# A Mamba layer with LayerNorm and a feed-forward layer: LayerNorm's negated mean, its variance plus epsilon and the convolution's carried columns move from VectorE to ScalarE, and the table of places is set anew

## The chip, the cores and the metric

The kernel runs on one core of one Trainium2 chip. The metric is the device time of one execution in microseconds (us). Before the change the median of three runs is 1082.27 us (1079.97 to 1092.38).

## The reference

The input is 4 sequences of 1024 rows with 256 values each. All is float32.

```python
xz = x @ in_proj_w.T;  x_, z = split(xz)                 # 512 channels each
xc = silu(depthwise_conv(x_, 4 taps) + conv_b)           # u
dt_low, B, C = split(u @ x_proj_w.T)                     # 16, 16, 16
delta = softplus(dt_low @ dt_proj_w.T + 2 * dt_proj_b)
state = exp(delta * A) * state + delta * B * u           # a scan over time, 16 states a channel
y = (sum over states of state * C + u * D) * silu(z)
x = layernorm(x + y @ out_proj_w.T)
x = layernorm(x + relu(x @ w1 + b1) @ w2 + b2)
# layernorm(x) = (x - mean) / sqrt(var + 1e-5), over the 256 values of a row
```

## The kernel before, in words

The rows are worked in 8 **units** of 512 time steps (a half sequence each). The channels lie on the partitions, 4 blocks of 128. Unit s is walked in 64 **slots** q. Two slots make one **step** t: one of the 16 states for two channel blocks, so a unit has 32 steps, 16 for each **half** (two blocks of channels); the last unit's halves are halves of the time instead, with instructions half as long. In a step

- SyncE (SP) loads the row of B (`bbc`, ring of 4) and of C (`cbc`, ring of 4) from DRAM, broadcast over the partitions;
- GpSimd (POOL) makes `dbu` = delta*u*B for both blocks in one instruction (ring of 3);
- ScalarE (ACT) makes `dA` = exp(delta*A), one instruction a slot, in PSUM (ring of 3);
- VectorE (DVE) scans, one instruction a slot (L718, in the last unit two of half the length, L711). In the even states from 0 to 12 the scan goes to `h`, and POOL multiplies by C (`gg`, L433, behind the dbu of two steps later); in the nine others it stays in PSUM and DVE multiplies by C (`gd`, L746 or L740);
- TensorE (PE) turns `gg` and `gd` and adds them into `y`.

All else of a unit is laid between these instructions by a table of places: each constant at the top of the file gives, for one kind of work and one engine, the slots in which that engine issues it. The work of the next unit's front (input product `X`, convolution `CONV`/`CV`/`U`, `XD`, `DT`, `LN`, `DELTA`, `DU`) lies in the slots of the unit before. The work behind the scan (`EV`, `YT`, `GATE`, `O`, LayerNorm 1, transposes `T`, the feed-forward layer `F1`, `F2`, LayerNorm 2, `OUT`) lies in the slots of the unit after, counted on beyond 64 for the second one. A group w, p is unit w's 256 rows of part p. For the last three groups the places are those of the first part, moved by the three numbers of `SHIFTS`. The engines' queues are in order: an instruction that waits for a semaphore holds all that is issued behind it on that engine. Semaphores say when something may start; the places only say the order on each engine.

LayerNorm of a group before the change: DVE takes `bn_stats` (L663) of each row block, `bn_aggr` (L667, L668) of both, waits for the second, then writes `nm` = -mean (L669) and `rs` = var + eps (L670), 128x2 each. POOL raises `rs` to -1/2 (L440, L443). ACT multiplies nm by rs (L462, L463) and normalizes the rows (L467). SP writes the rows out (L381).

At the start of each unit DVE puts the 3 columns ahead of the convolution's input `xs`: zeros for a new sequence (L681), or a copy of the last 3 columns of the unit before (L683, units 1, 3, 5 and 7).

## Time and profile before

| | |
|---|---|
| median of 3 runs | 1082.27 us |
| the profiled execution | 1082.01 us, of it span 1080.1 us |
| DVE busy | 982.5 us (91%) |
| POOL busy | 921.4 us (85%) |
| PE busy | 911.0 us (84%) |
| ACT busy | 712.4 us (66%) |

The span is the time from the first to the last instruction; 1.9 us of the execution lie outside it. Busy is the time in which an engine has an instruction under way, waits inside an instruction among it. Idle time of an engine is put down to what released the instruction that ended it.

### The profile page before, as it was taken

To read this page: it belongs to the slowest core of one execution; us is meant where nothing else is said; L and a number is where in the kernel's file an instruction comes from. 1 tells how busy PE (TensorE), PEld (TensorE's weight loads), DVE (VectorE), ACT (ScalarE), POOL (GpSimd) and SP (SyncE) were. 2 spreads that over 40 slices of the span, in tenths; PEclk is the share of its full clock that TensorE was granted. 3 is DMA by queue.
4 is the path that set the end of the run, shared out by engine and by line. 5 is a ranking of instruction groups with operands and counts; after the bars stand their busy time and mean duration, and the time that the engine had idled before them with its cause. 6 is when DMAs were issued, how large, how long until landed. Compare 5 with 4: busy or idle time off the path is not lost. (4 is left out here: it accounts for less than half of the span.)

```text
span 1080.1 us, 14588 instructions
## 1 busy us (share of the span) xinstructions
PE 911.0 (84%) x4416; PEld 647.2 (60%) x4416; DVE 982.5 (91%) x1421; ACT 712.4 (66%) x1362; POOL 921.4 (85%) x446
## 2 busy tenths in 40 slices
PE   7496648988899989988899989988889987769976
PEld 3143445667656765656756766667746665647865
DVE  0379999999999999999999999999999999999950
ACT  2764665668756786568746877568746787567733
POOL 2199999989989999989989989988989899989820
PEclk9798779999999999999999989999999999789998
DMA  6234544535434445444345454445344443222200
GB/s 209 71 114 169 167 145 139 172 124 175 141 128 151 159 153 160 151 144 160 140 129 170 137 175 130 161 149 169 120 145 135 151 162 110 63 73 73 66 14 26
DMA packets 87581, 143.97 MB, mean 133 GB/s; under 512 B 11088, under 2 KB 24912, under 8 KB 87504
## 3 DMA queue, kind: packets, MB, share of 16 engines
q1 hardware_dynamic: 87504, 143.05, 41.3%
q8 instruction: 35, 0.57, 0.2%
q14 instruction: 42, 0.34, 0.1%
HBM read 138.30 MB, written 4.72 MB: 132 GB/s over the span
## 5 line engine op out<-in xcount | busy, mean ns | idle before, releaser
L420 POOL TENSOR_TENSOR dbu<-du,bbc 128x1024 f32<-128x1024 f32 x224 | 525.2, 2366 | 0.1
L513 ACT ACTIVATE dA<-delta,A 128x512 f32<-128x512 f32 x448 | 300.2, 686 | 106.0 <-DVE gd L746 73.7
L433 POOL TENSOR_TENSOR gg<-h,cbc 128x1024 f32<-128x1024 f32 x112 | 264.7, 2363 | 62.6 <-DVE h L718 50.5
L823 PE MATMUL y<-ident,gd 128*128 128x128 f32 x1152 | 168.7, 284 | 54.9 <-DVE gd L746 47.3
L823 PEld LDWEIGHTS y<-ident,gd 128*128 128x128 f32 x1152 | 136.2, 145 | 88.9 <-DVE gd L746 64.5
L718 DVE TENSOR_TENSOR_SCAN dA<-dA,dbu 128x512 f32<-128x512 f32 x144 | 170.2, 1210 | 3.4 <-POOL dbu L420 2.4
L746 DVE TENSOR_TENSOR gd<-dA,cbc 128x512 f32<-128x512 f32 x252 | 164.7, 675 | 0.0
L718 DVE TENSOR_TENSOR_SCAN h<-dA,dbu 128x512 f32<-128x512 f32 x112 | 132.2, 1205 | 6.3 <-POOL dbu L420 4.8
L718 DVE TENSOR_TENSOR_SCAN dA<-dA,state,dbu 128x512 f32<-128x512 f32 x108 | 134.5, 1270 | 0.1
L812 PE MATMUL pb<-x1T,w 128*128 128x256 f32 x416 | 112.7, 419 | 21.4 <-ACT x1b L633 11.5
L823 PE MATMUL y<-ident,gg 128*128 128x128 f32 x896 | 118.9, 277 | 0.0
L823 PEld LDWEIGHTS y<-ident,gg 128*128 128x128 f32 x896 | 105.9, 143 | 20.6 <-issue 17.5
L812 PEld LDWEIGHTS pb<-x1T,w 128*128 128x128 f32 x416 | 82.1, 206 | 51.4 <-issue 19.3
L812 PE MATMUL pb<-w,hid 128*128 128x256 f32 x480 | 110.0, 379 | 0.9 <-ACT hid L639 0.9
L718 DVE TENSOR_TENSOR_SCAN h<-dA,state,dbu 128x512 f32<-128x512 f32 x84 | 104.5, 1267 | 2.2 <-ACT dA L513 2.0
L812 PEld LDWEIGHTS pb<-w,hid 128*128 128x128 f32 x480 | 89.2, 190 | 18.0 <-ACT hid L639 3.9
L812 PE MATMUL pc<-xz,winT 128*128 128x512 f32 x120 | 61.4, 636 | 25.6 <-DVE zg L779 12.6
L414 POOL TENSOR_TENSOR dbu<-du,bbc 128x1024 f32<-128x1024 f32 x32 | 74.9, 2361 | 1.2 <-DVE dA L711 1.1
L447 POOL TENSOR_TENSOR du<-delta,u 128x512 f32<-128x512 f32 x32 | 41.0, 1285 | 38.8 <-DVE delta L774 38.8
L506 ACT ACTIVATE dA<-delta,A 128x256 f32<-128x256 f32 x128 | 54.4, 465 | 22.4 <-DVE gd L740 17.9
L639 ACT ACTIVATE hid<-pb,b 128x256 f32<-128x256 f32 x104 | 43.3, 467 | 38.5 <-PE pb L812 38.5
L812 PE MATMUL pa<-xs,diagW 128*128 128x512 f32 x120 | 59.3, 630 | 6.7 <-ACT xs L543 6.7
(149 smaller groups left out, 1372.1 us busy)
## 6 DMA issues: line engine op xcount, KB each, us to landing
bbc<-bc_rows SPq DMA_DIRECT2D x224, 256.0 KB, 3.7
cbc<-bc_rows SPq DMA_DIRECT2D x224, 256.0 KB, 3.4
xT<-in_xT SPq DMA_DIRECT2D x8, 512.0 KB, 5.5
xz<-in_xT SPq DMA_DIRECT2D x8, 512.0 KB, 5.0
out<-y SPq DMA_DIRECT2D x16, 256.0 KB, 3.7
bbc<-bc_rows SPq DMA_DIRECT2D x32, 128.0 KB, 3.0
cbc<-bc_rows SPq DMA_DIRECT2D x32, 128.0 KB, 2.9
w<-in_w SPq DMA_DIRECT2D x2, 1024.0 KB, 8.0
```

The lines of the kernel that those rows point to most:

```text
L414: nc.gpsimd.tensor_tensor(dbu[:, t % DB_RING, :].rearrange("p (a l) -> p a l", a=KT), du[:, at:at + 2, :, half * HL:(half + 1) * HL].rearr ...
L420: nc.gpsimd.tensor_tensor(dbu[:, t % DB_RING, :].rearrange("p (a l) -> p a l", a=2), du[:, slot_of(s, 2 * half)], bbc[:, t % B_RING, :].un ...
L433: nc.gpsimd.tensor_tensor(gg[:, j % GG_RING, :].rearrange("p (a l) -> p a l", a=parts), h[:, j % H_RING, :].rearrange("p (a l) -> p a l", ...
L447: nc.gpsimd.tensor_tensor(du[:, at, c % 2, :], delta[:, at, c % 2, :], u[:, at, c % 2, :], ALU.mult).then_inc(s_du, 1)
L506: step = nc.scalar.activation(dA[:, i % DA_RING, a * HL:(a + 1) * HL], delta[:, slot_of(s, k), a, half * HL:(half + 1) * HL], ACT.Exp, sca ...
L513: nc.scalar.activation(dA[:, i % DA_RING, :], delta[:, slot_of(s, k), b, :], ACT.Exp, scale=A[:, k, n:n + 1]).then_inc(s_da, 1)
L639: nc.scalar.activation(hid[:, 2 * f + a, :], f1_bank(w, p, f)[:, a * PW:(a + 1) * PW], ACT.Relu, bias=b1[:, 2 * f + a:2 * f + a + 1]).then ...
L718: nc.vector.tensor_tensor_scan(out, a0, d0, 0.0 if first else state[:, KT * n + k:KT * n + k + 1], ALU.mult, ALU.add).then_inc(s_scan, 1)
L746: nc.vector.tensor_tensor(gd[:, j % GD_RING, :], dA[:, i % DA_RING, :], cbc[:, t % C_RING, :], ALU.mult).then_inc(s_cd, 1)
L812: return nc.tensor.matmul(out, lhsT, rhs, start=start, stop=stop)
L823: step = nc.tensor.matmul(y[:, at[0], at[1]:at[1] + P], src[:, a * width + tb * P:a * width + (tb + 1) * P], ident[:], start=fresh, stop=T ...
```

## The change

1. `nm` and `rs` are made by ACT in a new function `moments` (a Copy with scale -1 and an Identity with eps as its bias, 128x2 each), at places of their own (`M1_ACT`, `LAST_M1_ACT`, `M2_ACT`). DVE issues only the two bn_aggr, without the wait between them. POOL's power now waits for ACT's `s_eps1` or `s_eps2`.
2. The carried columns of `xs` are copied by ACT ahead of the unit's first `xs` block; DVE keeps the zeros.
3. `eps` is a new constant made by POOL at the start, and the softplus steps count on other semaphores.
4. The places are set anew.

```diff
-UD_ACT, OPEN_PE, EV_ACT = (-7, -5), 5, (36, 36)
-O_PE, R1_DVE, POW1_GP, N1_ACT = ((12, 12), (18, 18)), ((16, 18), (22, 23)), (21, 31), ((21, 22, 22), (31, 39, 39))
-F2_PE, R2_DVE = ((34, 35, 35, 36), (55, 55, 55, 58)), ((41, 49), (64, 68))
-POW2_GP, N2_ACT, OUT_SP = (55, 76), ((58, 59, 59), (80, 80, 87)), (64, 109)
-SHIFTS = (16, -34, -1)
+UD_ACT, OPEN_PE, EV_ACT = (-21, 0), 5, (39, 39)
+O_PE, R1_DVE, POW1_GP, N1_ACT = ((13, 14), (17, 18)), ((16, 17), (24, 31)), (23, 38), ((23, 24, 24), (42, 42, 43))
+F2_PE, R2_DVE = ((34, 36, 36, 36), (51, 51, 53, 55)), ((41, 45), (71, 82))
+POW2_GP, N2_ACT, OUT_SP = (51, 91), ((54, 58, 58), (103, 112, 120)), (55, 119)
+M1_ACT, LAST_M1_ACT, M2_ACT = (19, 35), (-8, 25), (47, 83)
+SHIFTS = (18, -30, 5)
...
+            def moments(mv, nm, rs, s_eps):
+
+                nc.scalar.activation(nm, mv[:, :, 0], ACT.Copy, scale=-1.0)
+                nc.scalar.activation(rs, mv[:, :, 1], ACT.Identity, bias=eps[:, 0:1]).then_inc(s_eps, 1)
+
...
                     for v, c in due(s, q, X_ACT, first=FIRST_X_ACT):
+                        if c == 0 and v % 2:
+                            act.wait_ge(s_cp, KT * v)
+                            nc.scalar.activation(xs[:, :, 0:HALO], xs[:, :, L:L + HALO], ACT.Copy).then_inc(s_halo, 1)
...
+                    for w, p, _ in due_rows(s, q, single(M1_ACT), single(LAST_M1_ACT)):
+                        act.wait_ge(s_var1, 2 * (2 * w + p + 1))
+                        moments(mv1[:, p], nm1[:, p], rs1[:, p], s_eps1)
...
-            def row_moments(stats, mv, nm, rs, s_var):
-
-                nc.vector.bn_aggr(mv[:, 0, :], stats[:, 0, :])
-                link(nc.vector.bn_aggr(mv[:, 1, :], stats[:, 1, :]))
-                nc.vector.tensor_scalar(nm, mv[:, :, 0], -1.0, None, ALU.mult)
-                nc.vector.tensor_scalar(rs, mv[:, :, 1], EPS, None, ALU.add).then_inc(s_var, 1)
+            def row_moments(stats, mv, s_var):
+
+                for t in range(2):
+                    nc.vector.bn_aggr(mv[:, t, :], stats[:, t, :]).then_inc(s_var, 1)
...
-                    else:
-                        nc.vector.tensor_copy(xs[:, :, 0:HALO], xs[:, :, L:L + HALO]).then_inc(s_halo, 1)
```

**The order on VectorE**, in unit 1, where the first group of unit 0 has its first LayerNorm. Before (L718 is the scan, L746 the product with C, L755 makes `u`):

```order
L663 BN_STATS stats<-x 128x6 x2
L718 SCALAR_TENSOR_TENSOR h<-dA,state,dbu 128x512
L755 SCALAR_TENSOR_TENSOR u<-pa,cv 128x512
L718 SCALAR_TENSOR_TENSOR dA<-dA,state,dbu 128x512
L667 BN_AGGR mv<-stats 128x2
L668 BN_AGGR mv<-stats 128x2
L669 TENSOR_SCALAR nm<-mv 128x2
L670 TENSOR_SCALAR rs<-mv 128x2
L718 SCALAR_TENSOR_TENSOR dA<-dA,state,dbu 128x512
L746 TENSOR_TENSOR gd<-dA,cbc 128x512 x2
```

The same place now:

```order
L675 BN_STATS stats<-x 128x6 x2
L725 SCALAR_TENSOR_TENSOR h<-dA,state,dbu 128x512
L680 BN_AGGR mv<-stats 128x2 x2
L725 SCALAR_TENSOR_TENSOR dA<-dA,state,dbu 128x512 x2
L753 TENSOR_TENSOR gd<-dA,cbc 128x512 x2
```

The two tensor_scalar are gone from DVE, and the bn_aggr stand one slot earlier.

**The order on SyncE's queue**, over the end of unit 2; the load that also waits for `s_rows` is the first row of B of unit 3 (its step 0). Before, with the output's write (L381) in slot 45:

```order
L381 DMA out<-y 128x2x256 [waits s_y2]
L347 DMA bbc<-bc_rows 128x512 [waits s_db]
L347 DMA cbc<-bc_rows 128x512 [waits s_cd]
...
L347 DMA bbc<-bc_rows 128x512 [waits s_db]
L347 DMA cbc<-bc_rows 128x512 [waits s_cg]
L347 DMA bbc<-bc_rows 128x512 [waits s_rows,s_db]
L347 DMA cbc<-bc_rows 128x512 [waits s_cd]
```

Now:

```order
L352 DMA cbc<-bc_rows 128x512 [waits s_cd]
L386 DMA out<-y 128x2x256 [waits s_y2] x2
L352 DMA bbc<-bc_rows 128x512 [waits s_db]
L352 DMA cbc<-bc_rows 128x512 [waits s_cg]
L352 DMA bbc<-bc_rows 128x512 [waits s_rows,s_db]
L352 DMA cbc<-bc_rows 128x512 [waits s_cd]
```

Both output writes of a unit now stand together, in slot 55, directly ahead of the load of B for step 31.

**The order on TensorE** at the end of the program: `pc<-x1T,w` and `pa<-x1T,w` are quarters of the feed-forward layer's first product for the last unit's first group, `pb<-w,hid` its second product, `y<-ident,gd` the last additions to y. Before:

```order
L812 MATMUL pc<-x1T,w 128x256 x4
L823 MATMUL y<-ident,gd 128x128 x4
L823 MATMUL y<-ident,gg 128x128 x8
L823 MATMUL y<-ident,gd 128x128 x4
L812 MATMUL pb<-w,hid 128x256 x4
L823 MATMUL y<-ident,gd 128x128 x4
L812 MATMUL pb<-w,hid 128x256 x4
L995 MATMUL pb<-ident,x1b 128x128 x2
L812 MATMUL pb<-w,hid 128x256 x4
L823 MATMUL y<-ident,gd 128x128 x4
L812 MATMUL pb<-w,hid 128x256 x4
```

Now:

```order
L830 MATMUL y<-ident,gd 128x128 x4
L819 MATMUL pa<-x1T,w 128x256 x4
L830 MATMUL y<-ident,gd 128x128 x8
L819 MATMUL pc<-x1T,w 128x256 x4
L819 MATMUL pb<-w,hid 128x256 x8
L1002 MATMUL pb<-ident,x1b 128x128 x2
```

The last quarter of the first product and the whole second product now stand behind the last additions to y. On ScalarE the rows there are now:

```order
L659 ACTIVATE hid<-pa,b 128x256 x2
L468 ACTIVATE nm<-mv 128x2
L469 ACTIVATE rs<-mv,eps 128x2
L659 ACTIVATE hid<-pc,b 128x256 x2
L659 ACTIVATE hid<-pa,b 128x256 x2
L659 ACTIVATE hid<-pc,b 128x256 x2
L532 ACTIVATE yT<-y 128x512 x2
```

The moments between the first two quarters of `hid` belong to the group before; DVE makes their bn_aggr behind its last `gd`.

## Rows read from the trace of the kernel before

**Rows 1.** The page's busy us, share and instructions by engine.

```profile
PE 911.0 (84%) x4416; PEld 647.2 (60%) x4416; DVE 982.5 (91%) x1421; ACT 712.4 (66%) x1362; POOL 921.4 (85%) x446
```

**Rows 2.** Windows: stretch, us, busy of PE, PEld, DVE, ACT, POOL, clock, DMA.

```profile
55.80:173.20 117.40, 81.07 (x341) 50.25 (x340) 110.46 (x153) 70.23 (x123) 111.56 (x51) 0.84 0.46 149
173.20:910.70 737.50, 663.00 (x3316) 475.62 (x3315) 730.90 (x997) 516.73 (x959) 686.21 (x325) 0.97 0.46 149
910.70:1035.40 124.70, 101.57 (x559) 83.38 (x558) 122.81 (x228) 82.20 (x206) 110.22 (x51) 0.92 0.24 69
```

**Rows 3.** Waits of POOL, 173.2 to 910.7: total us, times, longest.

```profile
POOL gg L433 <- DVE h L718: 46.0, 30, 3.0
```

**Rows 4.** Line L669 over the whole trace: ns minimum, median, maximum.

```profile
L669 DVE TENSOR_SCALAR nm<-mv x32: 169/1687/2294, 208.2 to 1074.8; 128x2 f32<-128x2 f32 x32
```

**Rows 5.** Timeline of POOL and of DVE near 333: start, us, instruction, idle before.

```profile
332.79 2.34 POOL L433 TENSOR_TENSOR gg<-h,cbc 128x1024 f32<-128x1024 f32 x1
...
332.86 2.29 DVE L669 TENSOR_SCALAR nm<-mv 128x2 f32<-128x2 f32 x1
335.07 0.15 DVE L670 TENSOR_SCALAR rs<-mv 128x2 f32<-128x2 f32 x1
```

**Rows 6.** Timeline of POOL and of DVE near 297, the carried columns.

```profile
295.32 4.66 POOL L420 TENSOR_TENSOR dbu<-du,bbc 128x1024 f32<-128x1024 f32 x2
...
297.01 3.00 DVE L683 COPY xs<-xs 128x12 f32<-128x12 f32 x1
...
302.98 2.35 POOL L433 TENSOR_TENSOR gg<-h,cbc 128x1024 f32<-128x1024 f32 x1 [3.00 <-DVE h L718]
```

**Rows 7.** Windows of line L669 alone: stretch, us, DVE busy.

```profile
173.20:910.70 737.50, 35.92 (x23) 0.97 0.46 149
910.70:1035.40 124.70, 5.14 (x5) 0.92 0.24 69
```

**Rows 8.** Windows of line L683 alone: stretch, us, DVE busy.

```profile
173.20:910.70 737.50, 9.54 (x3) 0.97 0.46 149
```

**Rows 9.** Timeline of POOL, a unit's later waits.

```profile
363.59 2.37 POOL L433 TENSOR_TENSOR gg<-h,cbc 128x1024 f32<-128x1024 f32 x1 [1.32 <-DVE h L718]
...
378.30 2.37 POOL L433 TENSOR_TENSOR gg<-h,cbc 128x1024 f32<-128x1024 f32 x1 [0.72 <-PE y L823]
```

**Rows 10.** Groups of ACT: line, operation, count, busy us, mean ns of one.

```profile
L488 ACT ACTIVATE state<-h 128x2 f32<-128x2 f32 x56 | 11.0, 197 | 16.6 <-DVE h L718 16.5
```

**Rows 11.** Timeline of SP's queue and POOL at the end of unit 3.

```profile
519.67 0.32 SPq L347 DMA_DIRECT2D bbc<-bc_rows  x1
...
522.55 2.38 POOL L433 TENSOR_TENSOR gg<-h,cbc 128x1024 f32<-128x1024 f32 x1
...
535.51 2.37 POOL L420 TENSOR_TENSOR dbu<-du,bbc 128x1024 f32<-128x1024 f32 x1
```

**Rows 12.** Timeline of ACT at the end of unit 3.

```profile
521.16 1.28 ACT L600 ACT_TABLE_LOAD   x1
...
527.30 1.30 ACT L513 ACTIVATE dA<-delta,A 128x512 f32<-128x512 f32 x2
...
531.42 1.07 ACT L467 ACTIVATE y<-y,nm,rs 128x256 f32<-128x256 f32 x2
```

**Rows 13.** The page's DMA issues: count, KB each, us to landing.

```profile
bbc<-bc_rows SPq DMA_DIRECT2D x224, 256.0 KB, 3.7
```

**Rows 14.** Timeline of DVE and of PE around the last scan.

```profile
1032.72 2.67 DVE L711 TENSOR_TENSOR_SCAN dA<-dA,state,dbu 128x256 f32<-128x256 f32 x4
1035.31 1.26 DVE L740 TENSOR_TENSOR gd<-dA,cbc 128x512 f32<-128x512 f32 x2
...
1034.07 1.89 PE L812 MATMUL pb<-w,hid 128*128 128x256 f32 x8
...
1042.37 0.38 PE L995 MATMUL pb<-ident,x1b 128*128 128x128 f32 x2
```

**Rows 15.** The page's group of `hid` on ACT: busy us, mean ns.

```profile
L639 ACT ACTIVATE hid<-pb,b 128x256 f32<-128x256 f32 x104 | 43.3, 467 | 38.5 <-PE pb L812 38.5
```

More of the change, by code:

```diff
@@ L34 @@
 POOL_STATES = (0, 2, 4, 6, 8, 10, 12)
-X_PE, X_ACT = (0, 0, 4, 15), (0, 2, 9, 18)
-CONV_PE, CV_ACT, U_DVE = (2, 2, 2, 2, 10, 11, 18, 18), (4, 5, 10, 10, 11, 15, 20, 20), (4, 11, 17, 21)
-XD_PE, XD_ACT = (20, 30), 31
-DT_PE, DT_ACT = (32, 34, 39, 43), (35, 35, 39, 39, 40, 40, 42, 42, 43, 44, 48, 51)
-DT_DVE, LN_ACT, DELTA_DVE = (38, 39, 39, 40, 47, 51, 52, 53), 55, (54, 54, 55, 55)
-DU_GP = (57, 59, 61, 63)
+X_PE, X_ACT = (0, 0, 4, 13), (1, 2, 9, 14)
+CONV_PE, CV_ACT, U_DVE = (2, 3, 3, 3, 8, 9, 16, 17), (4, 5, 9, 11, 12, 12, 19, 20), (4, 11, 13, 21)
+XD_PE, XD_ACT = (19, 28), 34
+DT_PE, DT_ACT = (32, 34, 39, 43), (35, 39, 39, 37, 39, 40, 43, 43, 44, 45, 49, 52)
+DT_DVE, LN_ACT, DELTA_DVE = (39, 40, 40, 41, 45, 49, 52, 53), 55, (54, 54, 55, 57)
+DU_GP = (57, 60, 63, 63)
 FIRST_X_PE, FIRST_X_ACT = (0, 1, 2, 3), (0, 1, 2, 3)
@@ L173, in build @@
         mhalf = sb("mhalf", [P, 2])
+        eps = sb("eps", [P, 1])
         ln1 = sb("ln1", [P, 1])
@@ L223, in build @@
         s_diag = sem("s_diag")
-        s_chain = sem("s_chain")
         s_ach = sem("s_ach")
@@ L237, in build @@
         s_t = sem("s_t")
+        s_te = sem("s_te")
         s_w = sem("s_w")
         s_ln = sem("s_ln")
+        s_fix = sem("s_fix")
         s_spv = sem("s_spv")
@@ L267, in build @@
         s_e2 = sem("s_e2")
+        s_eps1 = sem("s_eps1")
         s_rs1 = sem("s_rs1")
@@ L278, in build @@
         s_var2 = sem("s_var2")
+        s_eps2 = sem("s_eps2")
         s_rs2 = sem("s_rs2")
@@ L389, in _ @@
             nc.gpsimd.memset(mhalf[:], -0.5).then_inc(s_const, 1)
+            nc.gpsimd.memset(eps[:], EPS).then_inc(s_const, 1)
             gp.wait_ge(s_a, 1)
@@ L565, in _ @@
                         act.wait_ge(s_xd, v + 1)
-                        act.wait_ge(s_const, 4)
+                        act.wait_ge(s_const, 5)
                         if v:
@@ L587, in _ @@
                         elif part == 1:
-                            act.wait_ge(s_t, 3 * m + 2)
-                            nc.scalar.activation(t, t, ACT.Exp, scale=-1.0).then_inc(s_t, 1)
+                            act.wait_ge(s_t, 2 * m + 2)
+                            nc.scalar.activation(t, t, ACT.Exp, scale=-1.0).then_inc(s_te, 1)
                         else:
-                            act.wait_ge(s_t, 3 * m + 3)
+                            act.wait_ge(s_te, m + 1)
                             nc.scalar.activation(dt_bank(c), t, ACT.Identity, bias=one[:, 0:1]).then_inc(s_w, 1)
                     for v, _ in due(s, q, (LN_ACT,)):
-                        act.wait_ge(s_t, 3 * KT * (v + 1))
+                        act.wait_ge(s_te, KT * (v + 1))
                         for c in range(KT):
                             if c < 2:
-                                act.wait_ge(s_spv, 2 * (KT * v + c + 3))
+                                act.wait_ge(s_spv, KT * v + c + 3)
                             else:
@@ L613, in _ @@
                                              ACT.Copy).then_inc(s_e2, 1)
+                    for w, p, _ in due_rows(s, q, single(M1_ACT), single(LAST_M1_ACT)):
+                        act.wait_ge(s_var1, 2 * (2 * w + p + 1))
+                        moments(mv1[:, p], nm1[:, p], rs1[:, p], s_eps1)
+                    for w, p, _ in due_rows(s, q, single(M2_ACT)):
+                        act.wait_ge(s_var2, 2 * (2 * w + p + 1))
+                        moments(mv2[:, p], nm2[:, p], rs2[:, p], s_eps2)
                     for w, p, part in due_rows(s, q, N1_ACT, LAST_N1_ACT):
@@ L651, in _ @@
         def _(dve):
-            own = [0]
-            def link(ins):
-                own[0] += 1
-                ins.then_inc(s_chain, 1)
-                dve.wait_ge(s_chain, own[0])
             def row_stats(src, stats, s_st):
@@ L676, in _ @@
                 v = s + 1
-                if v < UNITS:
+                if v < UNITS and v % 2 == 0:
                     if v:
                         dve.wait_ge(s_cp, KT * v)
-                    if v % 2 == 0:
-                        nc.vector.memset(xs[:, :, 0:HALO], 0.0).then_inc(s_halo, 1)
-                    else:
-                        nc.vector.tensor_copy(xs[:, :, 0:HALO], xs[:, :, L:L + HALO]).then_inc(s_halo, 1)
+                    nc.vector.memset(xs[:, :, 0:HALO], 0.0).then_inc(s_halo, 1)
                 for q in range(QS):
@@ L828, in _ @@
             pe.wait_ge(s_load, LOADS)
-            pe.wait_ge(s_const, 3)
+            pe.wait_ge(s_const, 4)
             for s in range(-1, UNITS + 1):
```

36 lines of the change are left out of this document (18 added, 18 removed).

## The prediction, as it was put on record

> **What bounds the kernel now.** I first read the busy shares of the page [rows 1]: four engines over 65%, DVE first with 91%. Such a share mixes stages, so I read the windows next [rows 2]. Their borders are the starts of a unit's first `dbu` on POOL: unit 0; units 1 to 6, 737.5 us or 122.9 each; the last unit up to the last scan; and the tail. In units 1 to 6 DVE is busy 730.9 of 737.5 us: it bounds them. It is idle only 1.1 us a unit, whatever it waits for. POOL is busy 686.2 us, 114.4 a unit, and its idle time is nearly all one wait: `gg` for DVE's scan, 46.0 us in 30 waits [rows 3]. So POOL trails DVE, and it is second by only 7 us a unit.
>
> Then I looked at what DVE's busy time holds. `nm` writes two numbers a partition, yet its median is 1687 ns, its minimum 169 [rows 4]. The timeline shows why: `nm` starts at 332.86 while POOL's `gg` runs from 332.79 to 335.13, and ends at 335.15, some 20 ns behind it; `rs` right behind takes 0.15 us and adds 0.07 to the end [rows 5]. It is a wait for POOL that is counted as busy. The carried columns are worse: the copy starts at 297.01 while two `dbu` run back to back from 295.32 to 299.98, and it ends at 300.01; the next `gg` then idles 3.00 us for the scan that came late [rows 6].
>
> The Trainium skill names the mechanism ("SBUF — State Buffer", section "Who interferes with whom"): VectorE's two-port modes and GpSimd share a port pair, the one that issues first holds it for its whole instruction, the other fully blocks. The trace agrees for `nm`. It does not for the copy, which was issued before the second `dbu` and waited for that one too: by the page's rule alone this copy would cost about 0.7 us, the row says 3.0. The sum goes by the rows.
>
> **The change part by part.**
>
> *Taken off DVE.* In units 1 to 6: 23 `nm`, 35.9 us [rows 7]; 23 `rs` at 0.07 net, 1.7; three copies, 9.5 [rows 8]. Together 47.1 us, 7.9 a unit. DVE then has 730.9 - 47.1 = 683.8 us, 114.0 a unit, beside POOL's 114.4. The gain can't be 7.9, since POOL becomes as long. Floor of a unit: POOL's 114.4 with DVE's present idle 1.1, 115.5. Ceiling: unit 0 has no LayerNorm and no such stall but DVE's one long weight scaling, and it takes 117.4 with POOL busy 111.6, that is 5.8 over its busiest engine [rows 2]; 114.4 + 5.8 = 120.2.
>
> *What remains between them.* POOL's waits of 2 to 3 us follow an `nm` or the copy and go. Two kinds do not: the `gg` after the three own steps at the middle of a unit, where DVE has 2 scans and 2 products a step (1.32 us with no `nm` near), and the small one later in the unit (0.72) [rows 9]. I keep both: 2.0 us.
>
> *Added to ACT.* Two 128x2 activations a group; the nearest row has 197 ns for a 128x2 copy [rows 10], so 0.4 us a group, 1.6 a unit, 0.2 for the columns. ACT is busy 516.7 of 737.5 us, so this is hidden unless it holds up a `dA`. Each moments stands one to four slots behind its bn_aggr and behind the `dA` of its own slot, and ACT runs up to three slots ahead, so the wait is at most about one scan while DVE still has a full step to do: I cost it at nothing; without this cover it is 0.4 us for each of four, 1.6 a unit. POOL's powers stand 6 to 9 slots behind the bn_aggr, longer than before (3 to 8): nothing.
>
> *SP's queue.* The output writes move to slot 55, ahead of the load of B for step 31. They wait for the normalized rows, which ACT issues in slots 56 and 58, behind the Ln block. Before, that load was issued at 519.67 and its `dbu` began at 535.51 [rows 11]. Now: call L the start of ACT's table load for Ln (521.16). `dA` resumes at L + 6.1 and one takes 0.65 [rows 12]; with three `dA` and three normalizations of 0.5 to 0.6 the last rows stand at L + 9.7. SP then issues the write and the load at about L + 10.1, landing 3.7 us later [rows 13]: L + 13.8. POOL, from its `gg` of step 26 at 522.55 (L + 1.4, one scan behind L), has two products with C, two `dbu` and now two `du` ahead of that `dbu`, three before. A full instruction is 2.33 (4.66 for two [rows 6]), so a `du` is (535.51 - 522.55 - 4 x 2.33) / 3 = 1.21; now 4 x 2.33 + 2 x 1.21 = 11.7, and POOL is ready at L + 13.1 at the earliest. It waits about 0.7 us; with SP's issue time up to 1.0, I take 0.9 a unit. Lower bound 0, if POOL lags by a microsecond; upper bound 3.
>
> So a unit: 114.4 + 2.0 + 0.9 = 117.3, a gain of 5.6, six times 33.6 us.
>
> *The last unit* loses 5 `nm`, 5.1 us [rows 7], and 0.4 for `rs`: 5.5. POOL has 14 us of room there [rows 2], so it counts in full.
>
> *The tail.* Call E the last scan's end, 1035.39 before. PE had begun the second product of the first group's feed-forward at 1034.07, and ended at 1042.75, E + 7.4 [rows 14]. The rest of the tail, 37 us, hangs on that. Now ACT holds the second quarter of `hid` behind moments that wait for DVE's bn_aggr after the last `gd`: E + 1.26 + 0.25 for the bn_aggr, 0.4 for the moments, E + 1.9; that quarter of `hid` is two instructions of 0.47 [rows 15], E + 2.8; the last quarter of the first product needs its bank, 1.8, E + 4.6; its `hid`, E + 5.5; then the whole second product, four pieces of 1.73 to 1.89 and the additions, 7.6, E + 13.1. That is 5.7 us later. Two LayerNorms in the open cost two activations instead of DVE's pair, 0.3 us more each: 0.6. Together 6.3 us lost.
>
> Sum, against the profiled execution: span 1080.1 - 33.6 - 5.5 + 6.3 = 1047.3, and 1.9 outside it: **1049.2 us**. That execution took 1082.01, the median 1082.27, so nothing is to be corrected.
>
> **The rivals.**
>
> *A. The two engines lock step worse than I say, or PE does.* PE is busy 663.0 us in units 1 to 6, 110.5 a unit [rows 2]; in a unit of 117 that is 94%, and its queue waits in order for `gd`. Against it: its busy time includes waits inside a chain of matmuls, and POOL's wait for PE is seldom. A unit at the ceiling, 120.2: 2.7 x 6 = 16.2 saved; 1080.1 - 16.2 - 5.5 + 6.3 + 1.9 = 1066.6 us. Chance 0.15.
>
> *B. The balance is nearly perfect* and the load of step 31 comes in time, as the bn_aggr and statistics are now spread so that DVE's and POOL's sums never part by more than two steps' work. A unit at 115.5: 44.4 saved, 1038.4 us; with a tail that loses only half, 1035. Chance 0.16.
>
> *C. Slower.* SP's queue decides: if the normalized rows come so late (power, ACT's products with rs and Ln in one row) that the load of step 31 holds POOL by 10 us, a unit takes 124.4 and the time is 1080.1 + 9 - 5.5 + 6.3 + 1.9 = 1091.8. It decides from a wait of 8.5 us a unit on. Speaking for it: a new in-order wait ahead of a load in each unit. Against it: the sum above ends near 1. Chance 0.03.
>
> *D. It does nothing*: `nm`'s wait was only a place where DVE waited for POOL anyway, and returns as DVE waiting for `dbu`. Against it: POOL idles 51 us in these units [rows 2, 3]. A unit at 122: 1080 us. Chance 0.04.
>
> **How the numbers follow.** My own case (units of 116.5 to 118.8, 1042 to 1058) has 0.62. The range of 8 in 10 takes in B down to its 1035 and A up to 1067, beyond which lie C, D and the outer edges: 1035 to 1067. A measurement of this kernel tells about 1% from no change, 10.8 us. Faster by over 1% is below 1071.4: my case, A and B, less their edges, 0.91; within 1% (D, part of A) 0.06; slower 0.03.
>
> **What would show it.** Right: no DVE instruction of 128x2 above 0.3 us in the loop; DVE about 114 and POOL about 114.4 busy in a unit of about 117; POOL's waits for `h` down from 46 to about 12 us; POOL's `dbu` waiting for a DMA once a unit, near its end, about 1 us; and about 51 us from the last scan to the end. Wrong: waits of DVE for `dbu` or of `gg` for PE of several us a unit (A), none of POOL on a DMA (B), POOL held by 5 us or more at step 31 (C).

## The result, and the profile of the changed kernel

The changed kernel takes **1034.14 us** (median of 4 runs, 1032.61 to 1036.86). The kernel before, run beside it, took 1087.33 us (4 runs, 1079.97 to 1093.26). The ratio is 0.9517, with a 95% interval of 0.944 to 0.9594: 4 to 6% faster. The forecast was 1049.2 us with a range from 1035 to 1067, so the time lies 0.9 us below the range's lower end, at the size that rival B gave. The direction was right and so was the mechanism of the wait; the gain was larger than the sum. The profiled execution took 1036.86 us, 12.3 less than the sum; the other 2.7 us to the median are spread between executions.

The page of the changed kernel, its busy shares and the groups of `dbu` and `gg` on POOL:

```profile
PE 886.2 (86%) x4416; PEld 637.5 (62%) x4416; DVE 928.6 (90%) x1353; ACT 718.5 (69%) x1430; POOL 920.9 (89%) x447
...
L426 POOL TENSOR_TENSOR dbu<-du,bbc 128x1024 f32<-128x1024 f32 x224 | 526.6, 2374 | 5.3 <-DMA bbc<-bc_rows 2.9
...
L439 POOL TENSOR_TENSOR gg<-h,cbc 128x1024 f32<-128x1024 f32 x112 | 266.0, 2375 | 9.0 <-DVE h L725 5.7
```

DVE lost 53.9 us of busy time against [rows 1]; POOL kept its own. ACT gained 6.1 us.

The windows by stage, cut as in [rows 2]: unit 0, units 1 to 6, the last unit up to the last scan, the tail. The columns are the stretch, its us, the busy time of PE, PEld, DVE, ACT and POOL, the granted clock, the DMA share and GB/s.

```profile
57.13:172.30 115.17, 76.97 (x335) 49.07 (x334) 109.23 (x151) 67.31 (x118) 111.54 (x52) 0.84 0.48 154
172.30:866.40 694.10, 646.52 (x3328) 468.80 (x3326) 686.31 (x952) 522.99 (x1012) 685.75 (x325) 1.00 0.49 158
866.40:983.13 116.73, 91.25 (x530) 76.56 (x531) 116.23 (x217) 80.89 (x209) 110.11 (x51) 0.91 0.26 70
983.13:1034.90 51.77, 35.65 (x160) 28.96 (x158) 5.52 (x18) 17.03 (x46) 2.76 (x4) 0.91 0.05 16
```

The reader is to see two things. In units 1 to 6 DVE and POOL are now both busy for about 686 of 694.1 us, 114.4 and 114.3 a unit, as worked out. And a unit takes 115.7 us, not 117.3. The two profiled executions differ by 45.2 us of span:

| stretch | before | after | difference | by the sum |
|---|---|---|---|---|
| start to the first `dbu` | 55.8 | 57.1 | +1.3 | 0 |
| unit 0 | 117.4 | 115.2 | -2.2 | 0 |
| units 1 to 6 | 737.5 | 694.1 | -43.4 | -33.6 |
| last unit to the last scan | 124.7 | 116.7 | -8.0 | -5.5 |
| tail | 44.7 | 51.8 | +7.1 | +6.3 |

What is left of POOL's idle time in units 1 to 6 (the view of waits; total us, times, longest), to be held against [rows 3]:

```profile
POOL dbu L426 <- DMA bbc<-bc_rows: 2.9, 4, 1.3
POOL dbu L426 <- DVE dA L725: 2.3, 1, 2.3
POOL gg L439 <- DVE h L725: 2.3, 4, 0.9
```

The 46.0 us of `gg` for `h` are 2.3 us. The first two rows are one thing, and the one that the prediction's step on SP's queue foretold. Timelines of SP's queue and of POOL at the end of unit 3:

```profile
505.92 2.60 SPq L386 DMA_DIRECT2D out<-y  x2
508.57 0.47 SPq L352 DMA_DIRECT2D bbc<-bc_rows  x1
...
510.99 1.30 POOL L453 TENSOR_TENSOR du<-delta,u 128x512 f32<-128x512 f32 x1
513.23 2.36 POOL L426 TENSOR_TENSOR dbu<-du,bbc 128x1024 f32<-128x1024 f32 x1 [0.94 <-DMA bbc<-bc_rows]
```

SP stands behind the two output writes, the load of B for step 31 goes out at 508.57, and POOL waits for it. In unit 4 the row puts the wait down to DVE; the load of that place (the view of DMA issues over 624.90 to 625.44, the last number is us to landing) tells otherwise:

```profile
624.95 0.47 SPq L352 DMA_DIRECT2D bbc<-bc_rows  x1
...
630.25 2.37 POOL L426 TENSOR_TENSOR dbu<-du,bbc 128x1024 f32<-128x1024 f32 x1 [2.34 <-DVE dA L725]
```

```profile
bbc<-bc_rows SPq DMA_DIRECT2D x1, 256.0 KB, 5.2
```

Issued at 624.95 and landed 5.2 us later is 630.2, which is when `dbu` begins. So POOL's waits for that load are 0.3, 0.9, 2.3, 0.3 and 1.3 us in units 2 to 6 and none in unit 1: 5.2 us, 0.87 a unit.

The new activations on ACT and DVE's bn_aggr over the whole trace (ns minimum, median, maximum):

```profile
L468 ACT ACTIVATE nm<-mv x32: 190/203/209, 208.6 to 1029.5; 128x2 f32<-128x2 f32 x32
...
L469 ACT ACTIVATE rs<-mv,eps x32: 278/283/300, 208.7 to 1029.7; 128x2 f32<-128x2 f32 x32
...
L680 DVE BATCH_NORM_AGGREGATE mv<-stats x64: 143/151/182, 206.9 to 1029.4; 128x2 f32<-128x6 f32 x64
```

No DVE instruction of 128x2 is longer than 182 ns any more, against a median of 1687 in [rows 4].

The end of the last scan, on DVE, ACT and PE, to be held against [rows 14]:

```profile
983.03 1.27 DVE L747 TENSOR_TENSOR gd<-dA,cbc 128x512 f32<-128x512 f32 x2
984.22 0.24 DVE L680 BATCH_NORM_AGGREGATE mv<-stats 128x2 f32<-128x6 f32 x2
...
984.49 0.20 ACT L468 ACTIVATE nm<-mv 128x2 f32<-128x2 f32 x1 [2.89 <-DVE mv L680]
984.60 0.28 ACT L469 ACTIVATE rs<-mv,eps 128x2 f32<-128x2 f32 x1
984.79 0.82 ACT L659 ACTIVATE hid<-pc,b 128x256 f32<-128x256 f32 x2
...
985.66 1.99 PE L819 MATMUL pc<-x1T,w 128*128 128x256 f32 x8
988.58 3.72 PE L819 MATMUL pb<-w,hid 128*128 128x256 f32 x16 [0.93 <-ACT hid L659]
...
995.82 0.38 PE L1002 MATMUL pb<-ident,x1b 128*128 128x128 f32 x2
```

### The profile page after: what moved, and what is told of

It reads as the page before. It is cut to its first block and busy times, and to the rows that moved or that the text cites. A ratio compares the mean times of both kernels' runs of the same rounds, so it can differ in the third digit from the quotient of the medians.

```text
span 1034.9 us, 14589 instructions
## 1 busy us (share of the span) xinstructions
PE 886.2 (86%) x4416; PEld 637.5 (62%) x4416; DVE 928.6 (90%) x1353; ACT 718.5 (69%) x1430; POOL 920.9 (89%) x447
## 5 line engine op out<-in xcount | busy, mean ns | idle before, releaser
L830 PEld LDWEIGHTS y<-ident,gd 128*128 128x128 f32 x1152 | 139.6, 146 | 75.0 <-issue 35.7
L725 DVE TENSOR_TENSOR_SCAN h<-dA,dbu 128x512 f32<-128x512 f32 x112 | 131.9, 1204 | 5.3 <-POOL dbu L426 5.3
L819 PE MATMUL pb<-x1T,w 128*128 128x256 f32 x416 | 103.3, 392 | 28.5 <-ACT hid L659 14.8
L819 PEld LDWEIGHTS pb<-x1T,w 128*128 128x128 f32 x416 | 76.3, 192 | 55.7 <-ACT hid L659 24.3
L819 PE MATMUL pb<-woT,zg 128*128 128x256 f32 x256 | 60.8, 380 | 2.8 <-DVE zg L798 2.0
L819 PE MATMUL pa<-xs,diagW 128*128 128x512 f32 x120 | 56.4, 603 | 3.9 <-ACT xs L557 3.8
```

Of the source, the lines that this page charges most:

```text
L725: nc.vector.tensor_tensor_scan(out, a0, d0, 0.0 if first else state[:, KT * n + k:KT * n + k + 1], ALU.mult, ALU.add).then_inc(s_scan, 1)
L819: return nc.tensor.matmul(out, lhsT, rhs, start=start, stop=stop)
L830: step = nc.tensor.matmul(y[:, at[0], at[1]:at[1] + P], src[:, a * width + tb * P:a * width + (tb + 1) * P], ident[:], start=fresh, stop=T ...
```

## The experiments

Each kernel was timed against the kernel before on the same chip, in four groups: the repeat of the changed kernel, the moves alone, the places alone and the single columns in the first; the tail, the output, the columns back and the softplus in the second; the rest but the last in the third; the last by itself. The kernel before had medians of 1083.0 to 1085.4 us in them, so ratios are what compares across groups. "A unit" is the mean of units 1 to 6 in the profiled execution.

**The changed kernel again**, beside the first experiments.

> The changed kernel once more, beside the others on the same chip: 1034 us, 1030 to 1038, with GpSimd's dbu of step 31 waiting 0 to 1.5 us for its row of B in units 2 to 6.

Measured: 1032.65 us (1031.99 to 1034.08), ratio 0.9533 (0.9491 to 0.9576). Units 1 to 6 took 690.3 us, 115.05 each, against 115.7 in the first profile; the wait for the load of step 31 was 2.5 us over the whole trace. The same program differs by 0.6 us a unit from one execution to the next, and the load's wait is part of it.

**The moves alone, with the places of before.** The table of places is that of before, and the moments stand where it had room:

```diff
-M1_ACT, LAST_M1_ACT, M2_ACT = (19, 35), (-8, 25), (47, 83)
-SHIFTS = (18, -30, 5)
+M1_ACT, LAST_M1_ACT, M2_ACT = (19, 24), (-11, 16), (50, 69)
+SHIFTS = (16, -34, -1)
```

> The moves to ScalarE alone: negated mean, variance plus epsilon and carried columns are made by ScalarE, and all other places are those of the kernel before (moments at 19, 24 and 50, 69). Theory 1 (the port wait was the whole thing, and the waits of GpSimd that I had kept were only VectorE's debt from it): units 1 to 6 fall from 122.9 to 116.5 us or less, the time to about 1040 or less, since the tail keeps its old order. Theory 2 (half of the gain is the new places): a unit stays at 118 to 120, the time at 1048 to 1062, and GpSimd's gg still waits over 3 us a unit for VectorE.

Measured: 1038.89 us (1036.83 to 1039.51), ratio 0.9586 (0.9543 to 0.9629). Its window of units 1 to 6, and its waits of POOL in it:

```profile
173.50:870.90 697.40, 647.81 (x3315) 470.52 (x3314) 685.25 (x948) 523.05 (x1008) 685.28 (x324) 0.99 0.48 157
```

```profile
POOL gg L439 <- DVE h L725: 7.6, 15, 0.8
POOL gg L439 <- PE y L830: 3.5, 2, 3.0
POOL gg L439 <- DVE dA L725: 0.7, 1, 0.7
```

116.2 us a unit, of which POOL is idle 2.0. The moves bring most of the gain.

These 2.0 us look like the 2.0 that the prediction kept, but they are mostly others. The `gg` at mid-unit, the eighth of a unit, waited 0.6 to 1.8 us in each of the six units before (1.32 in [rows 9], unit 2). Here it doesn't wait in any of them. In unit 2 it is the first row, and the tenth `gg` the second:

```profile
351.08 2.37 POOL L439 TENSOR_TENSOR gg<-h,cbc 128x1024 f32<-128x1024 f32 x1
...
365.38 2.36 POOL L439 TENSOR_TENSOR gg<-h,cbc 128x1024 f32<-128x1024 f32 x1 [0.31 <-DVE h L725]
```

What stays are the waits of the tenth and the eleventh `gg`, at 76 to 77 and at 84 to 85 us into a unit, 1.1 us a unit together. Waits for PE and for `dA` and short ones near a unit's start make the rest, 0.8 a unit.

On ACT the moments wait for DVE here: `nm` for `mv` 29 times, 55.0 us over the trace, against 9.2 us in 7 waits in the changed kernel. What is queued behind them can be late: DVE waited for `dA` 8.9 us in 13 waits in units 1 to 6, against 4.4 before the change and 0.5 in the changed kernel. Six or seven of the 13, 5.3 to 5.7 us, stand behind moments that had waited; in the longest, 2.2 us, a `hid` behind the moments waited for PE too. The other six stand behind copies of `x1T` and `x1b`. So "nothing" for the moments held with the new places and not with the old ones.

**The places alone, with the moves undone.** The changed kernel's table, but `nm`, `rs` and the copy of the columns on DVE:

```diff
-                for t in range(2):
-                    nc.vector.bn_aggr(mv[:, t, :], stats[:, t, :]).then_inc(s_var, 1)
+                nc.vector.bn_aggr(mv[:, 0, :], stats[:, 0, :])
+                link(nc.vector.bn_aggr(mv[:, 1, :], stats[:, 1, :]))
+                nc.vector.tensor_scalar(nm, mv[:, :, 0], -1.0, None, ALU.mult)
+                nc.vector.tensor_scalar(rs, mv[:, :, 1], EPS, None, ALU.add).then_inc(s_var, 1)
```

> The new places alone: negated mean, variance plus epsilon and carried columns are made by VectorE again, at the places where the changed kernel has its bn_aggr. Theory 1: VectorE's busy time is what it was, its first 128x2 instruction again ends with GpSimd's, and units 1 to 6 are at 122 to 123; with the longer tail the time is 1084 to 1090, not faster than before. Theory 2: the places give 2 us a unit by themselves, 1072 to 1078.

Measured: 1094.46 us (1090.32 to 1099.2), ratio 1.0099 (1.0065 to 1.0133), slower than before and than either theory had it; 123.4 us a unit. Unit 0, without any LayerNorm, took 115.1. With the new places it took 115.1 or 115.2 in ten profiles, with the old ones 116.3 to 117.4 in four, so that gain comes from the places. `nm` in this kernel, and the timeline of DVE and POOL around its longest:

```profile
L685 DVE TENSOR_SCALAR nm<-mv x32: 168/1046/5644, 208.2 to 1085.6; 128x2 f32<-128x2 f32 x32
```

```profile
696.74 4.70 POOL L427 TENSOR_TENSOR dbu<-du,bbc 128x1024 f32<-128x1024 f32 x2
...
700.45 5.64 DVE L685 TENSOR_SCALAR nm<-mv 128x2 f32<-128x2 f32 x1
701.38 2.38 POOL L440 TENSOR_TENSOR gg<-h,cbc 128x1024 f32<-128x1024 f32 x1
703.69 2.38 POOL L427 TENSOR_TENSOR dbu<-du,bbc 128x1024 f32<-128x1024 f32 x1
```

`nm` came at 700.45, in the middle of a `dbu`, and waited for the rest of it, for the `gg` and for the next `dbu`, each of which began behind another without a gap; it ended at 706.09, 20 to 30 ns behind the last. It is the copy of [rows 6] again, three instructions long. The Trainium skill says ("SBUF — State Buffer", section "Who interferes with whom") that whoever issues first gets the pair for its instruction. By that rule this wait would have been 1.0 us. The row shows 5.6: a waiting DVE instruction can be passed over.

It isn't always. Four of the 32 `nm` waited like this one, 5.0 to 5.6 us. Twelve others got in at the end of the POOL instruction under way, though POOL's next followed it without a gap. One of them, with POOL's row before and behind it:

```profile
261.74 2.36 POOL L440 TENSOR_TENSOR gg<-h,cbc 128x1024 f32<-128x1024 f32 x1 [0.94 <-DVE h L734]
262.44 1.70 DVE L685 TENSOR_SCALAR nm<-mv 128x2 f32<-128x2 f32 x1
264.07 2.35 POOL L427 TENSOR_TENSOR dbu<-du,bbc 128x1024 f32<-128x1024 f32 x1
```

In three places `rs`, right behind such an `nm`, then waited 2.39 to 2.40 us for POOL's next instruction. What decides whether a waiting instruction gets in isn't shown.

**The moments on DVE, one column at a time**, in the kernel before. Nothing leaves DVE; each 128x2 instruction is written as two of 128x1.

```diff
-                nc.vector.tensor_scalar(nm, mv[:, :, 0], -1.0, None, ALU.mult)
-                nc.vector.tensor_scalar(rs, mv[:, :, 1], EPS, None, ALU.add).then_inc(s_var, 1)
+                for t in range(2):
+                    nc.vector.tensor_scalar(nm[:, t:t + 1], mv[:, t, 0:1], -1.0, None, ALU.mult)
+                for t in range(2):
+                    step = nc.vector.tensor_scalar(rs[:, t:t + 1], mv[:, t, 1:2], EPS, None, ALU.add)
+                step.then_inc(s_var, 1)
```

> The kernel before with one thing changed: VectorE makes the negated mean and the variance plus epsilon one column at a time (four instructions of 128x1 instead of two of 128x2), nothing moves. Theory 1 (only an instruction that reads and writes SBUF in two halves through both ports waits for GpSimd, and one column can't be halved): each of the four takes 0.15 to 0.17 us, none ends with a GpSimd instruction; units 1 to 6 lose 35.9 + 1.7 us and gain 23 x 0.35 = 8, a unit of 118 to 119, the time 1052 to 1060. Rival (every VectorE instruction between SBUF and SBUF waits for GpSimd): the first of the four still has a median near 1.7 us and the time is 1080 to 1090.

Measured: 1049.17 us (1047.67 to 1051.68), ratio 0.968 (0.9628 to 0.9731), 118.45 us a unit. All 128 of these instructions:

```profile
L670 DVE TENSOR_SCALAR nm<-mv x64: 143/148/155, 208.8 to 1044.4; 128x1 f32<-128x1 f32 x64
```

```profile
L672 DVE TENSOR_SCALAR rs<-mv x64: 142/144/145, 208.9 to 1044.5; 128x1 f32<-128x1 f32 x64
```

None waited for POOL, though 103 of them began and ended while one of its instructions ran. The same arithmetic on the same operands, with the same engine running beside it: only the shape took the wait away. So it is the form that waits, not LayerNorm's place, and some two thirds of the gain (3.2 of the 4.7% in the same group) need no other engine. The mid-unit wait of `gg` went with it: 0.4 us in one unit of six, and nothing in the others, with every place as before. The Trainium skill's rule for the form ("VectorE: DVE Perf Modes", section "What auto-detection actually checks") asks for one source and a destination in SBUF with their outermost non-unit dimensions both even or equal. A single column has no such dimension, and the trace agrees: 0.15 us against a median of 1.69.

**Single columns with the new places.** The changed kernel, but its moments on DVE as in the last diff, with the wait behind the second bn_aggr; the copy stays on ACT.

> The changed kernel with negated mean and variance plus epsilon made by VectorE, but one column at a time (128x1), at the places of its bn_aggr; ScalarE makes the carried columns. Theory (what counts is the wait for GpSimd; once it is gone, it matters little which engine has the four small instructions): VectorE has 0.35 us more a group, 1.4 a unit, a unit of 115.5 to 116.5, 1036 to 1042. Rival (ScalarE's part is worth more, since VectorE is as long as GpSimd): a unit of 117 or more, 1045 to 1050.

Measured: 1041.99 us (1038.72 to 1042.11), ratio 0.9605 (0.957 to 0.964), 116.3 us a unit. `gg` waited 6.5 us for `h` in units 1 to 6, and `dbu` 5.2 for the load of step 31. Without any port wait ACT's way still measured better, by 0.7 to 0.9% by the ratios, whose intervals overlap. DVE is busy 693.1 us in these units, against 686.3 in the changed kernel. Since DVE is as long as POOL here, each of its small instructions is likely to count.

**Three columns at a time.** The kernel of the single columns in the places of before, and its copy of the carried columns (128x12, as four blocks of three) split into four of 128x3. A length of three is odd; source and destination are equal.

```diff
-                        nc.vector.tensor_copy(xs[:, :, 0:HALO], xs[:, :, L:L + HALO]).then_inc(s_halo, 1)
+                        for c in range(KT):
+                            step = nc.vector.tensor_copy(xs[:, c, 0:HALO], xs[:, c, L:L + HALO])
+                        step.then_inc(s_halo, 1)
```

> The one-column kernel (places and engines of the kernel before, negated mean and variance plus epsilon column by column) with the carried columns copied as four 128x3 instead of one 128x12. Theory by the Trainium skill (VectorE's page on its modes: one source and the destination in SBUF, with outermost sizes even or equal): 3 equals 3, so the first of the four still waits for GpSimd, 0.6 to 3.5 us, and nothing is gained, 1048 to 1051. Rival (an odd size keeps it to one port): each copy takes about 0.15 us, 2.4 us less in each of three units, 1042 to 1046.

Measured: 1048.83 us (1046.79 to 1057.2), ratio 0.9693 (0.965 to 0.9736), no different from the kernel with one copy. The timeline of POOL and DVE at the start of unit 2:

```profile
290.84 6.96 POOL L420 TENSOR_TENSOR dbu<-du,bbc 128x1024 f32<-128x1024 f32 x3
...
294.31 3.72 DVE L687 COPY xs<-xs 128x3 f32<-128x3 f32 x4
...
301.01 2.34 POOL L433 TENSOR_TENSOR gg<-h,cbc 128x1024 f32<-128x1024 f32 x1 [3.21 <-DVE h L723]
```

The first of the four took 3.5 us at each of the three places in mid-run, up to the end of POOL's last `dbu` of the row; the other three ran in 0.15 each while POOL stood still, so they don't show whether they would have waited. So three columns wait as two or twelve do. Here the same section of the Trainium skill and the trace agree on its words "or equal".

**The columns' copy back on DVE**, in the changed kernel.

```diff
-                        if c == 0 and v % 2:
-                            act.wait_ge(s_cp, KT * v)
-                            nc.scalar.activation(xs[:, :, 0:HALO], xs[:, :, L:L + HALO], ACT.Copy).then_inc(s_halo, 1)
...
+                        nc.vector.tensor_copy(xs[:, :, 0:HALO], xs[:, :, L:L + HALO]).then_inc(s_halo, 1)
```

> The changed kernel with the copy of the carried columns back on VectorE, at the start of units 1, 3, 5 and 7. Theory (each wait for GpSimd's instructions costs its length, for VectorE has no slack): three copies of 3.0 us in the loop, 7 to 9 us, 1039 to 1042. Rival (GpSimd is the longer engine now, so VectorE can lose 3 us once in two units): 1033 to 1036.

Measured: 1038.8 us (1035.26 to 1040.05), ratio 0.956 (0.9515 to 0.9605). The changed kernel had 1032.65 and 1034.14, so the copy is worth 5 to 6 us by the medians, in another group of runs, between what the theory and the rival gave. In unit 2 the timeline of POOL and DVE reads:

```profile
287.18 6.96 POOL L426 TENSOR_TENSOR dbu<-du,bbc 128x1024 f32<-128x1024 f32 x3
...
290.58 3.60 DVE L690 COPY xs<-xs 128x12 f32<-128x12 f32 x1
...
296.49 2.35 POOL L439 TENSOR_TENSOR gg<-h,cbc 128x1024 f32<-128x1024 f32 x1 [2.35 <-DVE h L725]
```

That unit took 122.1 us, the other five 115.0 to 116.1. In it POOL waited 4.7 us for `h` and 2.4 for the load of step 31. The other two copies in mid-run, at 527.39 and 758.46, began while the first of two `dbu` ran and got in ahead of the second: 1.57 and 1.62 us, and their units took 116.1 and 115.1. So a wait of 3.6 us came with a loss of about 7 in its unit, and two of 1.6 with 1 or none. A port wait isn't charged at its length: it puts DVE behind, and what POOL then waits for is likely to depend on how far ahead DVE was.

**The output's writes later**, out of the way of the load of step 31: slot 60 for 55, and shifts of their own.

```diff
-POW2_GP, N2_ACT, OUT_SP = (51, 91), ((54, 58, 58), (103, 112, 120)), (55, 119)
+POW2_GP, N2_ACT, OUT_SP = (51, 91), ((54, 58, 58), (103, 112, 120)), (60, 127)
+OUT_SHIFTS = (13, -35, 0)
```

> The changed kernel with the output writes moved behind the loads of B and C that they held: slots 60 and 63 instead of 55 (for the last groups they stay where they were). Theory: no wait of GpSimd's dbu for a row of B is left; GpSimd sets a unit's length, so what it waited (0.9 us a unit by the prediction, 2.2 to 2.6 us in four units by the traces) comes off: 1029 to 1031. Rival (the slack between the engines swallows it): 1032 to 1034, no change.

Measured: 1031.54 us (1030.51 to 1032.72), ratio 0.9499 (0.9457 to 0.9541). Its window and POOL's waits in it:

```profile
171.90:859.60 687.70, 641.77 (x3326) 466.03 (x3324) 684.76 (x952) 522.59 (x1010) 685.31 (x324) 1.00 0.48 159
```

```profile
POOL gg L440 <- DVE h L726: 2.2, 4, 0.9
```

No `dbu` waits for a load any more, and a unit takes 114.6 us: POOL's 114.2 and 0.4. The whole time is 1 to 3 us less than the changed kernel's, inside what two groups of runs can tell. The profiled execution gained nothing on the repeat (span 1030.7 against 1030.0): its tail took 54.3 us, 2.5 more. Of these, 0.8 stand ahead of the end of the second product, and in the rest the granted clock fell to the lower level once more, for 3.4 us from 17.2 us behind the last scan on.

**The tail in the order of before.** The last unit's first group gets its feed-forward work four slots earlier, as before.

```diff
-LAST_POW1_GP, LAST_N1_ACT = (-7, 54), ((-7, -5, -4), (29, 30, 32))
+LAST_POW1_GP, LAST_N1_ACT = (-9, 54), ((-9, -9, -8), (29, 30, 32))
...
-M1_ACT, LAST_M1_ACT, M2_ACT = (19, 35), (-8, 25), (47, 83)
+M1_ACT, LAST_M1_ACT, M2_ACT = (19, 35), (-12, 25), (47, 83)
...
-SHIFTS = (18, -30, 5)
+SHIFTS = (18, -34, 5)
+M2_SHIFTS = (24, -34, 5)
```

> The changed kernel with the last unit's first group set earlier again: the shift is -34 instead of -30, its LayerNorm 1 follows at (-12; -9; -9, -9, -8), and the moments that stood between two quarters of hid come seven slots later, behind them. TensorE then has the whole first product ahead of the last additions to y. Theory (the tail's 7 us are the order on TensorE): second product done at about E + 8 instead of E + 13, the tail 52 to 46.5, the time 5 to 6 us under the changed kernel's 1033, about 1028. Rival (the four slots only move the work from behind the last scan to ahead of it, where VectorE waits for it): the last unit grows by as much and the time stays at 1031 to 1034.

Measured: 1037.03 us (1035.26 to 1038.5), ratio 0.9549 (0.9498 to 0.96). The windows of the last unit up to the last scan and of the tail, and the wait of DVE for ACT in the last unit:

```profile
864.20:988.10 123.90, 95.29 (x546) 79.80 (x546) 115.99 (x216) 82.91 (x214) 110.12 (x51) 0.93 0.23 66
988.10:1034.80 46.70, 31.66 (x144) 26.09 (x142) 5.52 (x18) 15.07 (x40) 2.77 (x4) 0.90 0.05 17
```

```profile
DVE dA L719 <- ACT dA L518: 6.7, 3, 5.0
```

The tail fell by 5.1 us, as the theory had it, and the last unit grew by 7.2, as the rival had it. In the longest wait ACT's copy `x1T` had stood 5.2 us for PE, which was busy with the two products, and held the next `dA`. In the changed kernel DVE waits 0.2 us in this stretch. From the last unit's first `dbu` to the end of the second product of the feed-forward it is 131.9 us, in the changed kernel 129.8 (129.5 in its repeat), before 132.1. The two terms are one account: matmuls that stand ahead of the last scan aren't behind it, but ACT and DVE wait for them there.

**The first softplus block by block**, not in pairs, in unit 0's setup alone:

```diff
+FIRST_DT_ACT = (35, 36, 37, 38, 39, 40, 41, 42, 43, 44, 45, 46)
...
-                    for v, at in due(s, q, DT_ACT):
+                    for v, at in due(s, q, DT_ACT, first=FIRST_DT_ACT):
```

> The changed kernel with ScalarE's softplus steps of the first unit in their old order, block by block, instead of the second block's first steps ahead of the first block's exponential. Theory (the first dbu came 1.3 us later for this order): first dbu back from 57.1 (56.4 in the second profile) to about 55.8, the time 1 us lower, within what a measurement can tell. Rival: it hangs on the input loads, no change in the first dbu relative to the first product.

Measured: 1032.74 us (1031.71 to 1033.31), ratio 0.9509 (0.9467 to 0.955): as the changed kernel. From the first `cv` to the first `du` it is 31.56 us before, 31.55 with the moves alone, 32.53 in the changed kernel and 32.02 here: the new places cost 1.0 us ahead of the first scan, and the order of the softplus is half of it.

**All that helped, together**: the writes later, the softplus block by block, the first `u*D` product of ACT (`UD_ACT`) back behind the table load for Ln, and the second moments that stood among the last unit's `hid` moved behind them.

```diff
-                    for g, half, b in due_half(s, q, *UD_ACT):
+                    for g, half, b in due_half(s, q, *UD_ACT, first=(-7, -5)):
...
+M2_SHIFTS = (24, -30, 5)
```

> The changed kernel with four places mended: the output writes behind the loads they held (slots 60 and 63), the first unit's softplus steps block by block, the first unit's u times D behind its Ln instead of inside the softplus, and in the last unit the moments behind the four quarters of hid. Theory: units 2 to 6 as in the run with the later writes (114.6 a unit, 0.4 to 1.0 under the changed kernel's two profiles), the start 1.0 us shorter counted from the first convolution output (31.5 to the first du instead of 32.5), the tail 0.2: about 1.5 us under that of the run with the later writes, 1030, which only just is a difference beside the changed kernel's 1033. Rival: the start is hidden by the input loads and the writes by the slack, 1032 to 1034.

Measured: **1029.87 us** (1029.22 to 1031.98, 5 runs), ratio 0.9507 (0.9482 to 0.9533). The time lies below all runs of the changed kernel, but on another chip, and the intervals of the ratios overlap: that it beats the kernel before is shown, that it beats the changed one isn't: the medians say 3 to 4 us, the ratios 1 to 3. From `cv` to `du` it takes 31.45 us, all of the 1.0 is back, and a unit takes 114.65. The second product of the tail ended 13.9 us behind the last scan, and so it did in the kernel with the writes later, whose moments weren't moved: moving them behind `hid` brought nothing.

**The last unit's places of before, in that version.** By the account above, the stretch to the second product is shortest with the moves and the old places (127.7 us). So the groups of the last three units got the places of before, the rest stayed.

```diff
+            elif w >= LAST - 2:
+                slots = rows(old)[p]
...
-                slots = [at + (shifts or SHIFTS)[special] for at in tasks[0]]
+                slots = [at + OLD_SHIFTS[special] for at in rows(old)[0]]
```

> The best version so far (output writes later, first softplus block by block, first ud behind Ln) with the work of the last unit and its neighbours put back to the places of before (moments where the moves with the old places had them); units 1 to 6 keep the new places but for the layer norms of unit 5, that lie in unit 6. Theory: the new last unit is no gain, taken as one stretch with what follows it. From the first dbu of the last unit to the end of the second product behind the last scan the moves with the old places took 127.7 us, the changed kernel 129.8 and 129.5, the best version 130.9. Here 127.5 to 129, with the last scan ending 7 to 8 us ahead of that product and not 13.9: the time falls by 2 to 3 us, to 1026.5 to 1028.5. Rival: the last unit's gain needs its other places too (gating, z), or unit 6 loses what it got by its new places: 1030 to 1033.

Measured: 1044.54 us (1043.55 to 1046.15, 6 runs), ratio 0.9641 (0.9603 to 0.9679). Neither was right. Its windows of units 1 to 5, of unit 6, and of the last unit up to the last scan:

```profile
170.92:744.56 573.64, 535.33 (x2780) 389.21 (x2779) 571.15 (x777) 434.30 (x832) 570.83 (x271) 1.00 0.49 161
744.56:869.05 124.49, 107.97 (x532) 78.09 (x531) 113.17 (x174) 84.92 (x174) 114.53 (x56) 0.96 0.43 137
869.05:994.68 125.63, 99.47 (x574) 82.37 (x573) 118.78 (x219) 85.89 (x221) 110.27 (x51) 0.95 0.23 68
```

Units 1 to 5 keep their 114.7. Unit 6, where the two sets of places meet, has the same work and takes 124.5: DVE waits 8.7 us for `dA` and POOL 8.4 for `h`. The last unit grows too, and to the second product it is 133.0 us. ACT, which makes `dA`, waits there for PE (`hid` 9.9 us, `xs` 6.9) and for the moments' `mv` (6.0). This one mixture of two sets of places costs more than either set.

## Why the prediction was right, and where it fell short

**What bounds the kernel.** Right. DVE set the pace with 7 us a unit over POOL, part of its busy time was waiting for POOL, and with the wait gone both engines stand at 114.3 to 114.4 a unit. The kernel with single columns shows that it is the wait of that form. Rival D is out.

**Taken off DVE.** Sized right: 683.8 us were worked out for units 1 to 6, 686.3 measured.

**"What remains between them ... I keep both: 2.0 us."** This is the step that failed. 12.0 us of POOL's waits were kept in units 1 to 6 and 2.7 found (with 0.4 for `delta`): that is 9.3 of the 9.8 us by which these units came out below the sum. The two waits failed for different reasons.

The first, 1.32 us at mid-unit, was read as one that stays because no `nm` was near. An `nm` of 2.14 us had ended 16 us ahead of it, and that was near enough: with the moves alone and with the single columns, both in the places of before, it is gone, but for 0.4 us in one unit. It was DVE's debt from the port wait, two thirds of the 2.0. The second, 0.72 us later in the unit, belongs to the order: it and the one behind it stay in the old places, 1.1 us a unit with the moves alone, and are 1.8 us in all six units with the new ones. The prediction carried it over to an order that the change replaced. Which of the moved instructions takes it away wasn't tried. That POOL idles 2.0 us a unit with the moves alone is chance and no support for the term: 0.8 of it are waits that weren't kept.

**Added to ACT, at nothing.** Right for the new places. The durations were 0.20 and 0.28, not 0.20 each. With the old places DVE waited 8.9 us for `dA`, 5.3 to 5.7 of them behind the same activations.

**SP's queue.** Right in mechanism and in mean: 0.9 us a unit foretold, 0.87 measured (0 to 2.3), and it goes when the writes are moved. That the mean fits so well is partly luck: in the repeat it is 0.4, and in unit 3 two misses nearly cancel. The load went out at L + 9.5 and not L + 10.1, and took 4.6 us to land (5.2 in unit 4) and not the 3.7 of [rows 13].

**The last unit and the tail.** The tail was followed step by step, and each stood within 0.4 us. With E = 983.13: the bn_aggr ended at E + 1.3 (foretold 1.5), the moments at E + 1.8 (1.9), the first product's last quarter at E + 4.5 (4.6), the second product at E + 13.1 (13.1). The further tail was 1.4 us longer, not 0.6; PE's matmuls of the last group account for 1.1 of it. Before, its transposes began at 1054.13 and its second product at 1065.43, 11.3 us; now 12.4. The windows of the changed kernel over these matmuls, the granted clock third from the end:

```profile
1007.80:1012.80 5.00, 4.31 (x12) 3.27 (x13) 0.00 (x0) 1.33 (x3) 0.00 (x0) 0.54 0.02 7
1012.80:1016.00 3.20, 3.20 (x11) 2.60 (x10) 0.00 (x0) 0.99 (x3) 0.00 (x0) 0.65 0.00 0
```

They follow an idle stretch of PE of 4.65 us (4.44 before). From the first transpose on they ran 6.8 us at the lower of the clock's two levels, against 4.7 before. The last unit gave 8.0 us, not 5.5. The prediction added it and the tail as if they were apart. They aren't: the tail's loss is work that the last unit no longer holds. Taken as one, 0.2 us lost were foretold to the second product, and 2.2 gained were measured.

**Unit 0 and the start, at nothing.** Missed: 2.2 us gained and 1.3 lost. Most of both comes from the new places, which the prediction read only where a wait of LayerNorm stood. Unit 0 took 115.1 also with the moves undone. Of the 1.3, 1.0 is the order ahead of the first `du`; the rest is the start of `cv`, which comes with the inputs' loads.

**The rivals.** A is out: `gg` waits for PE nowhere in units 1 to 6. PE's busy time fell from 663.0 to 646.5 us with the same matmuls, but that doesn't show that part of it was waiting, as the prediction suspected. The granted clock in these units rose from 0.97 to 1.00: PE was busy for 34.7 us at the lower level before and for 6.8 now. If such work takes twice as long there, an estimate, 14 of the 16.5 us are the clock's. B had the size, 115.5 a unit, but half of its reasons: the debts do even out, while the load of step 31 does come late. With that load in time a unit takes 114.6, less than B's floor, since POOL's idle time can fall below the 1.1 us that this floor took over from DVE's. C's wait is real and a tenth of what it would take.
